# One step less of distance in the second SAGE layer's pipeline: relu beside the mix, inversion second on VectorE

**Profiler page.** One profiled execution on the slowest core, in us unless ns is written; L12 is line 12 of the kernel. 1 busy time (PEld: TensorE's weight loads), 2 busy tenths in 40 slices (PEclk: granted clock), 3 DMA queues, 4 the chain that ended last, 5 costly groups with the idle time before them and its releaser, 6 DMA issues. The chain is left out here.

```text
span 2628.4 us, 61062 instructions
## 1 busy us (share of the span) xinstructions
PE 2102.5 (80%) x12354; PEld 1602.1 (61%) x12452; DVE 2022.4 (77%) x5260; ACT 1821.0 (69%) x6996; POOL 1638.9 (62%) x1705
## 2 busy tenths in 40 slices
PE   0589999999999688868999249979997888798872
PEld 0266666666666577755555148868886565566651
DVE  6779999999999577767999878859998343477762
ACT  0379999999999477765555016549897666677762
POOL 1076777776777577727777013358784777647786
PEclk9599999999999799988999659989999999989997
DMA  1068888888788688855555009977776888754441
GB/s 38 1 207 263 263 267 265 267 263 264 254 267 272 182 242 238 236 172 134 148 144 140 16 24 304 327 210 235 233 233 198 239 250 257 229 145 123 125 120 40
DMA packets 645099, 514.94 MB, mean 196 GB/s; under 512 B 88315, under 2 KB 529010, under 8 KB 644996
## 3 DMA queue, kind: packets, MB, share of 16 engines
q1 hardware_dynamic: 600658, 426.24, 52.5%
q0 software_dynamic: 43904, 87.26, 12.7%
q10 hardware_dynamic: 462, 0.60, 0.1%
HBM read 259.32 MB, written 256.90 MB: 196 GB/s over the span
## 5 line engine op out<-in xcount | busy, mean ns | idle before, releaser
L2188 POOL DMA_INDIRECT out<-gi_OUT,gi_now x196 | 233.8, 1193 | 93.8 <-issue 50.0
L966 POOL DMA_INDIRECT dn_XD<-x,dn_ends x196 | 194.4, 992 | 150.4 <-DMA x_own<-dn_XD 101.9
L966 POOL DMA_INDIRECT dn_XS<-x,dn_ends x196 | 203.0, 1036 | 97.8 <-DMA dn_ends<-ends_i 51.3
L841 POOL DMA_INDIRECT lg_XS<-tab,lg_src_now x196 | 195.2, 996 | 85.7 <-issue 55.2
L1045 PE MATMUL dn_bank<-pair_mix,dn_YT 128*128 128x256 f32 x784 | 195.3, 392 | 58.3 <-DVE dn_YT L1150 58.2
L880 ACT ACTIVATE dn_sp_square<-dn_Y 128x128 f32<-128x128 f32 x784 | 230.5, 303 | 2.0 <-DVE dn_Y L1181 2.0
L823 POOL DMA_INDIRECT gc_XS<-tab,gc_src_now x196 | 197.4, 1007 | 53.9 <-issue 46.0
L823 POOL DMA_INDIRECT ga_XS<-tab,ga_src_now x196 | 186.4, 951 | 65.9 <-issue 47.2
L823 POOL DMA_INDIRECT s_XS<-tab,s_src_now x196 | 187.8, 958 | 62.0 <-issue 43.4
L1045 PEld LDWEIGHTS dn_bank<-pair_mix,dn_YT 128*128 128x128 f32 x784 | 140.9, 189 | 96.3 <-DVE dn_YT L1150 80.9
L1702 PE MATMUL ga_bank<-w_cat,ga_DFT 128*128 128x396 f32 x392 | 156.6, 523 | 7.6 <-DVE ga_Z L1781 5.1
(11 more groups left out here) (411 smaller groups left out, 7512.6 us busy)
## 6 DMA issues: line engine op xcount, KB each, us to landing
dn_X<-x SPq DMA_DIRECT2D x98, 256.0 KB
tab<-dn_X1R SPq DMA_DIRECT2D x98, 256.0 KB
tab<-dn_H1R SPq DMA_DIRECT2D x98, 256.0 KB
tab<-dn_X2R SPq DMA_DIRECT2D x98, 256.0 KB
tab<-dn_X3R SPq DMA_DIRECT2D x98, 256.0 KB
x_own<-dn_XD SPq DMA_DIRECT2D x98, 128.0 KB
tab<-dn_HR SPq DMA_DIRECT2D x98, 128.0 KB
s_XD<-tab SPq DMA_DIRECT2D x49, 256.0 KB
```

The source lines that it names most:

```text
L841: pool.indirect_dma_start(self.bufs[b][:, j * T:(j + 1) * T], None, self.table, bass.IndirectOffsetOnAxis(ap=self.now[b][:, j:j + 1], axis ...
L966: pool.indirect_dma_start(buf[b][:, j * T:(j + 1) * T], None, x, bass.IndirectOffsetOnAxis(ap=ends[b][:, j, which:which + 1], axis=0)).the ...
L2188: pool.indirect_dma_start(out, bass.IndirectOffsetOnAxis(ap=now[b][:, j:j + 1], axis=0), OUT[b][:, j * T:(j + 1) * T], None, bounds_check= ...
```

**Timings so far.**

- median of three: 2627.25 us
- profiled execution: 2630.13 us
- its span: 2628.4 us
- PE, DVE busy: 2102.5 us (80%), 2022.4 us (77%)
- ACT, POOL busy: 1821.0 us (69%), 1638.9 us (62%)
- DMA: 514.94 MB, mean 196 GB/s

**Reference program.**

```python
def _sage_conv(h, src, dst, Wl, bl, Wr, n_nodes):
    msg = h[src]
    agg = jax.ops.segment_sum(msg, dst, num_segments=n_nodes)
    deg = jax.ops.segment_sum(jnp.ones((src.shape[0],), h.dtype), dst, num_segments=n_nodes)
    agg = agg / jnp.maximum(deg, 1.0)[:, None]
    return agg @ Wl + bl + h @ Wr
...
h = jax.nn.relu(_sage_conv(x, src, dst, Wl1, bl1, Wr1, n))
h = jax.nn.relu(_sage_conv(h, src, dst, Wl2, bl2, Wr2, n))
...
x = _layernorm(x + _L0_gnn_ref(...), axis=-1)
```

**Change tried.** All stages of the phase keep their work. The relu moves from distance 5 to 4, the mix's own; the residual add and the measuring from 6 to 5, the root, the inversion and the scaling from 7 to 6, the store from 8 to 7 and the load of the layer's input from 4 to 3. In VectorE's table the inversion moves from fourth to second place, behind the mix.

```diff
-    LAG = 8
+    LAG = 7
...
-                steps(sp, k.NG, LAG, lambda at: rounds(at, [(0, load), (0, edges.load(sp)), (4, load_x), (5, edges.store(sp)), (LAG, store)]), RING)
+                steps(sp, k.NG, LAG, lambda at: rounds(at, [(0, load), (0, edges.load(sp)), (3, load_x), (5, edges.store(sp)), (LAG, store)]), RING)
...
-                    (4, copy_base), (7, lambda g, h, b: ln.root(act, k.eps[:, 0:1], g, b)), (2, copy_own),
-                    (4, edges.take(act)), (2, edges.copy(act)), (5, relu), (7, scale)]), RING)
+                    (4, copy_base), (6, lambda g, h, b: ln.root(act, k.eps[:, 0:1], g, b)), (2, copy_own),
+                    (4, edges.take(act)), (2, edges.copy(act)), (4, relu), (6, scale)]), RING)
...
-                    (4, mix), (2, total), (6, add_x), (7, lambda g, h, b: ln.invert(dve, g, b)), (6, measure)]), RING)
+                    (4, mix), (6, lambda g, h, b: ln.invert(dve, g, b)), (2, total), (5, add_x), (5, measure)]), RING)
```

**Outcome.** The edit saved 0.91% of the run time.

The changed kernel took 2604.68 us (median of 4 runs, 2601.32 to 2607.69), the kernel before 2630.65 us in the same comparison (2625.13 to 2634.46). The ratio is 0.9909, 95% interval [0.989, 0.9929]: 24 us less by the ratio. The forecast was 2609 us, from 2600 to 2621.

A forecast was written before the change was run, and what follows sets the result against it. GpSimd's gathers were to limit the step at about 5.25 us: 0.47 us over some 32 steps gives 15 us, the drain 3 to 5, together about 18 us less, so 2609 us, from 2600 to 2621.

The forecast's parts named there:

- ScalarE's 4.5: Second SAGE layer: ScalarE's step without the wait for the inversion shrinks from 5.72 towards 4.5 us.
- the wait of 1.45 us: Second SAGE layer: ScalarE, its relu done, stands for VectorE's inversion, 45.0 us over the stretch; the change removes this wait.
- GpSimd's gathers: Second SAGE layer: 5.0 us a group, 5.1 to 5.3 with issue gaps; GpSimd becomes the limit at about 5.25 us.
- VectorE's step: Second SAGE layer: VectorE's step shrinks towards its busy time of 4.4 to 4.7 us.
- The drain: End of the second SAGE layer's phase: one step less gives 3 to 5 us.
- The steps' share: Second SAGE layer: 0.47 us saved in each of some 32 steady steps gives 15 us.
- The feared contention of the DMA engines: DMA already 0.84 busy: later gathers make TensorE wait, step 5.9 us or more, about 2636 us; slower had chance 0.05.
- The relu beside the mix: ScalarE's relu, moved into the mix's step, loses 0.1 to 0.2 us at most, as the mix ends near its start.

**Why the prediction was right, and which terms were off.**

**The main cause: ScalarE's scaling no longer waits for VectorE's inversion.** Before, VectorE took the inversion behind mix, scan and residual add; ScalarE had its relu done and stood 45.0 us in 180 for it, 1.45 us a step, and its next base copy, for which the mix waits, stood behind the scaling. VectorE in turn stood 34.1 us in 180 in front of that mix (8.9 of it put down to the base copy, the rest to no other engine). It was a ring of two engines: base copy, mix, scan, add, inversion, scaling, base copy, 5.72 us around. After the change no wait is left in front of the scaling, and 9.0 us in front of the mix. With the inversion put second on VectorE and nothing else changed, the kernel took 2613.07 us beside 2631.78 (ratio 0.9932), and in these 180 us the wait was gone. With everything else of the change but not that, it took 2629.35 us (ratio 0.9992), and 44.0 us of waits stood where 46.4 had been. So the place of one small stage in VectorE's order is the main part of the gain: 0.68 of 0.91 per cent by the ratios, 19.8 of 22.5 us by the length of the phase in the traces. The Trainium skill, page "TensorE: Matmul & The Clock Gate", section on architectural detail (the array as 16 sub-arrays), under engine queue depths, says that ScalarE's and VectorE's queues are strictly first in, first out; the trace of the kernel before agrees, since the base copy, whose product TensorE had finished by 1007.39 us, started only at 1011.21, behind scalings that had begun at 1009.66. Three of its rows, the root, that product and the inversion's first instruction:

```profile
1005.96 0.29 ACT L150 ACTIVATE s_ln_std<-s_ln_mv,eps 128x4 f32<-128x4 f32 x1
...
1006.34 1.05 PE L1563 MATMUL s_bank<-wr,s_XDT 128*128 128x128 f32 x8
...
1009.26 0.17 DVE L158 RECIPROCAL s_ln_rstd<-s_ln_std 128x4 f32<-128x4 f32 x1
```

**The size: the step fell to 5.2 us, not to ScalarE's 4.5.** Of the wait of 1.45 us the forecast counted only 0.47 us as gain, because GpSimd's gathers would become the limit at about 5.25 us a group. Measured: 5.26 us by the scalings in 180 us, and 5.23 us from the first to the last transposition (250.9 us over 48). That the gathers lie just below is shown: with three of four statistics instructions taken off VectorE, 0.58 us a step, the step only fell to 5.17 us, the time was 2605.83 us, and TensorE began to wait for gathered rows, 16.8 us in 180. That they alone set the 5.23 us is not shown. The Trainium skill, page "Perfetto Trace Analysis", section on the DMA instruction of GpSimd (SWDGE), says that the profiler ends such an instruction when its descriptors are written and not when the data has landed. The trace of that lighter kernel agrees: the last gather of one group shows as 0.97 us from 997.88 us, and TensorE still stood 1.72 us waiting for the rows before it began to transpose them at 1003.56.

**VectorE's step was sized too low, and this is where the forecast had luck.** It was put at 4.4 to 4.7 us; as the profile counts it, it needs nearly the whole 5.26. From 950 to 1130 us of the changed kernel its idle time in front of the mix, the scan and the aggregation, 9.0, 7.9 and 5.3 us, is put down to its own issue and its own earlier instruction, but for 0.4 us of the scan's and 1.6 us of the mix's that is not assigned. The forecast had counted instructions and left these gaps out. TensorE waited for no gathered rows in these 180 us, so the rows speak for VectorE as the limit there, with the gathers' floor 0.06 us below it. Had VectorE's step come out longer still, the forecast would have promised too much. Whether VectorE alone would have held the step at 5.2 us with faster gathers was not tried. ScalarE's part of the freed time became a new wait in front of the root, 32.3 us over 34 steps, 0.95 us each; 27.7 us of it are put down to VectorE's moments.

**The drain.** The time from the last transposition to the last scaling was forecast to lose 3 to 5 us by one step less, and the sum of 18 us took the 3; measured 5.7 us (22.6 to 16.9). This term was too small: the drain gained twice, 3.3 us from steps that lost the wait (with the inversion moved alone) and 3.0 us from the shorter distance (with the distances moved alone). The forecast counted only the second.

**The steps' share** was 15 us in the forecast, over 32 steady steps, and 17.6 us in the trace. By the timelines the last 33 intervals gave 14.5 us (188.1 to 173.6), as forecast, and the first 15 gave 3.0 (80.0 to 77.0), which the forecast had left out. The steps' 2.6 us and the drain's 2.7 us beyond the forecast, less 0.9 lost at the start of the phase, make up what lies between the forecast's 18 us and the 22.5 us of the traces.

**The feared contention of the DMA engines did not come.** The forecast's way to the other side was that gathers would land later with everything issued closer together. The DMA share rose from 0.84 to 0.89, but TensorE waited for no gathered rows from 950 to 1130 us, and the phase got faster.

The relu beside the mix cost next to nothing, as forecast: ScalarE stood 1.0 us in front of its 35 relus in 180 us, 0.2 us of it put down to the mix.

**What to carry to other kernels.**

When two in-order engines hand work back and forth, look at what stands in front of a small stage in its engine's order: here two instructions of 0.17 and 0.16 us, the root they need ready 3.0 us earlier (1006.25 against 1009.26 us), held up another engine for 1.45 us because three long ones went first. Then size the gain by the next floor, not by the wait: take the engine that feeds the phase, subtract its waits for the phase's own buffers, and divide by the groups (here 167.4 us over 33.5 groups, 5.0 us; the 5.17 measured with the lighter VectorE lie 0.2 higher). Do the same for every other engine of the phase with its gaps and not by its busy time alone: VectorE, put at 4.4 to 4.7 us, filled 5.2. One step less of distance was worth little here: 3.0 us of the drain, less 1.0 us at the start of the phase.

**What was not expected of the hardware.**

With the lighter VectorE GpSimd is the floor of the phase, and TensorE waits for its rows, while it shows as busy for only 38.53 of 50 us (1000 to 1050): between two gathers of 0.94 us it stands 0.30 us for nothing that the profile shows, and 0.16 us behind its own index copy. A busy share of 77% can be an engine that sets the pace.

GpSimd's index copy takes longer where it meets VectorE's residual add. In the full change an index copy of GpSimd took at most 0.21 us in 30 of 49 groups, but from 950 to 1130 us six took 0.66 to 0.71 us. All six ran while VectorE's residual add ran, and ended 0.03 to 0.04 us after it, as here:

```profile
1077.98 0.67 DVE L1620 TENSOR_TENSOR s_Y<-s_HR,s_XR 128x512 f32<-128x512 f32 x1
1077.98 0.71 POOL L814 COPY s_src_now<-srcp_i 128x4 int32 x1
```

So a gather floor read from one schedule can shift with the next: GpSimd's groups followed each other at 5.08 us in most steps of the kernel before until its buffers were full, and at 5.30 us on average over the last 33 groups of the full change. How much of the difference the meeting with the add makes was not tried alone.

The shorter distances cost about 1 us at the start of the phase: first gather to first transposition took 9.1, 9.2 and 9.5 us in the three kernels with them, 8.2 and 8.3 us in the two without. The load of the layer's input is issued a step sooner there; whether this delays the first rows was not tried alone.
